# A four-layer graph network on one core: the same work in a new sequence, dense chunks placed 10, 5, 1, 5, 4 by stage

## The chip, the cores and the metric

The kernel runs on one core of a Trainium2 chip. The metric is the device time of one execution in microseconds (us). The engines are TensorE (PE, with its weight loads as PEld), VectorE (DVE), ScalarE (ACT), GpSimd (POOL) and the queue of SyncE (SP). They meet at semaphores only; each runs its own instructions in the order of the program.

## The reference

Four graph layers follow each other on 100000 nodes of 64 features with 25000 edges sorted by destination. Each layer normalizes, applies relu, and adds its result to `x`:

```python
h = jnp.maximum(_layernorm(x, axis=-1), 0.0)
x = x + _L0_gnn_ref(h, ...)   # weighted sum over edges, one 64x64 product
h = jnp.maximum(_layernorm(x, axis=-1), 0.0)
x = x + _L1_gnn_ref(h, ...)   # segment_sum(h[src] + edge_attr), then a two-layer MLP
h = jnp.maximum(_layernorm(x, axis=-1), 0.0)
x = x + _L2_gnn_ref(h, ...)   # relu(h @ W_self + mean(h[src]) @ W_neigh + bias)
h = jnp.maximum(_layernorm(x, axis=-1), 0.0)
x = x + _L3_gnn_ref(h, ...)   # four attention heads, and two hops of averaging
```

## The kernel before, in words

Two kinds of work share the engines. **Dense chunks** take every node as if it had no edge: 25 chunks of 32 columns of 125 nodes. A chunk is loaded into `din`, its statistics are taken on DVE, its first two of four units (8 columns each) are normalized on DVE and the others on ACT, PE transposes and multiplies (`dense_lin`), DVE adds the result into `dout` (`chunk_lin`). Then it is normalized again (`chunk_norm`), a product with relu runs on PE and ACT (`dense_relu`), DVE adds (`chunk_relu`), and SP stores it. **Edge work** treats the 25000 edges in five groups (`G` = 5) of 40 columns and five units. Per stage and group POOL gathers 40 times a column of source rows from the table `xt` into `Xs`, DVE takes statistics (`src_scales`) and normalizes the first units (`src_first`), PE and ACT form a linear product (`lin`), DVE sums edges of one destination by 64 scans (`scan`), and the rows of the destinations (`xd`, alternately `xdg` and `dbuf`) get the layer's result and are stored as the next table.

I number the stages 0 to 4, as `s_st` parts them. Stage 0 to 3 are the first to the fourth round over the groups, and a round of gathers begins only when the stage before is marked done (`mark("st")`). Stage 1 ends in `mlp`, stage 2 in `sage` (own rows through `tmpB`, sums through `tmpA`), stage 3 in scores (`take_scores`), and stage 4 gathers the hop's rows into `Y`, which was cleared before. In stage 4 DVE does the softmax, then the last chunks (`LAST_CHUNKS` = 5), then per group `messages`, `final_rows`, two scans; POOL scatters each group's rows to the output after the gathers.

The order of all this is written out by hand, once per engine. Three shared things tie it: the scratch `sm` of the statistics exists once, so statistics, the square root on ACT (`root`) and `scales` must follow each other before the next statistics; four PSUM banks (`ring`) pass results from PE to DVE in strict order, a fifth result waiting until the first is used; and the root stands in ACT's queue at a fixed place among normalizations and evacuations. In `dense_relu` that place is behind the first evacuation:

```python
for k in range(units + 2):
    if k == 2 and between:
        between()                      # a root of the next chunk
    if VU <= k < units:
        normed(dst, src, scales, UC * k, UC).then_inc(s_h, 1)
```

and in stage 2 the own rows of group g - 1 are finished after the scan of group g:

```python
add_positive(cols(Xs, g), GU)
scan(Y, g, True)
if 0 < g < G - 1:
    own_result(g - 1)
```

Of the kernel before, what the change touches and what calls it, by code (L numbers as in the profile page):

```python
# [25 lines left out]
P = 125  # L26
# [20 lines left out]
LAST_CHUNKS = NODES // DC - 4 * G  # L47
# [31 lines left out]
def gnn_kernel(nc, a, out):  # L79
# [82 lines left out]
    sm = sb("sm", [P, 6, GC])  # L162
# [163 lines left out]
    s_g1 = sem("hop_rows_stored")  # L326
    s_out = [sem("rows_scattered_{z}".format(z=z)) for z in "ab"]
# [59 lines left out]
    with nc.Block() as block:  # L387
# [3 lines left out]
        def _(sp):  # L391
# [85 lines left out]
            for g in range(G):  # L477
# [7 lines left out]
                next_chunk()  # L485
                if g < G - 1:
                    x_store(0, g, xd0[g % 2])
                dense_store()
# [3 lines left out]
            for g in range(G):  # L492
                for lo, hi in PARTS:
                    sp.dma_start(Y[lo:hi, g * GC:(g + 1) * GC, :], ea_v[lo:hi, g * GC:(g + 1) * GC, :]).then_inc(s_ea[g], 16)
            for g in range(G):
                next_chunk()
                if g > 0:
                    x_store(1, g - 1, xdg)
                    x_stored()
                    x_load(1, g)  # L500
                if g == G - 1:
                    x_store(1, g, xdg)
                    boundary_store(xt[1], bx)
                    x_stored()
                    x_load(2, 0)
                dense_store()
            dense_stored()
            x_load(2, 1, 1)

            for g in range(G):  # L510
                if g > 0:
                    x_store(2, g - 1, xd[(g - 1) % 2])
                    if g < G - 1:
                        x_stored()
                        x_load(2, g + 1, (g + 1) % 2)
            x_store(2, G - 1, xd[0])
# [4 lines left out]
            for g in range(G):  # L521
                next_chunk()
                sp.wait_ge(s_xa, see.add("xa"))
                x_load(3, (g + 1) % G)
                if g == G - 1:
                    hop_store(g)
                    boundary_store(gt, bs[:, 0, :])
                dense_store()
                if g < G - 1:
                    hop_store(g)  # L530
# [12 lines left out]
        def _(pool):  # L543
# [102 lines left out]
            for stage in range(1, STAGES):  # L646
# [6 lines left out]
                for g in range(G):  # L653
                    if stage < 4:
                        group(g, stage * G + g, s_gx, lambda t, s: gather(Xs_l[:, t, :], xt[(stage - 1) % 2], ROWS, rep_i_l, t, s))
                    else:
                        group(g, stage * G + g, s_gx, lambda t, s: gather(Y[:, t, :], gt, ROWS, rep_i_l, t, s))
# [12 lines left out]
        def _(pe):  # L670
# [34 lines left out]
            def ready(k, name):  # L705
                if k < VU:
# [35 lines left out]
            def lin(src, col, units, w, r, name="e"):  # L742

                for k in range(units + 1):
                    if k < units:
                        ready(k, name)
# [1238 lines left out]
```

## Time and profile before

| | |
|---|---|
| median of 3 runs | 2673.21 us (2671.39 to 2673.86) |
| profiled execution, its own time | 2669.49 us |
| its span, first to last instruction | 2667.9 us |
| busy: DVE, POOL, PE, PEld, ACT | 1814.1, 1542.3, 1250.7, 982.6, 934.0 us |
| mean granted TensorE clock | 0.708 of full speed |

Read the span as five stages between marks on DVE: stage 0 begins at 239.5 us after the set-up, the others at 746.6, 1192.2, 1557.4 and 2036.5 us. No engine is busy all the time; a stage is as long as the chain of waits between DVE, ACT and PE makes it, or as long as POOL's gathers.

### The profile page before, as it was taken

What the parts mean: (1) busy time and instruction counts of PE and PEld (TensorE: products, weight loads), DVE (VectorE), ACT (ScalarE), POOL (GpSimd) and SP (SyncE); (2) the same over time, 40 slices, a digit from 0 to 9 for tenths busy, and PEclk for the clock granted to TensorE, in tenths of its full rate; (3) what the DMA queues carried; (4) which work ended last, traced back from release to release, by engine and by line L of the source; (5) the groups of instructions that cost most, each with busy time, mean ns of one, the idle gap of its engine ahead of it and who ended that gap; (6) DMA issues with size and microseconds to landing.
All of it is one profiled execution on the core that took longest, in us unless ns stands there. A gap on an engine that the chain in (4) does not pass through costs nothing.

```text
span 2667.9 us, 26791 instructions
## 1 busy us (share of the span) xinstructions
PE 1250.7 (47%) x6540; PEld 982.6 (37%) x6540; DVE 1814.1 (68%) x7318; ACT 934.0 (35%) x2617; POOL 1542.3 (58%) x1451
## 2 busy tenths in 40 slices
PE   0474554454353565561245443644552355645530
PEld 0464444343342454441235443533541234323320
DVE  4688888889867766752568635576557755799970
ACT  0375353443332333331235333633452244200100
POOL 2777767772058775007777148774003777437776
PEclk9956787887776767775678775665665576877765
DMA  4311223231135133222012221321221022101110
GB/s 96 98 26 37 54 70 89 56 90 45 47 74 132 36 75 73 70 61 58 5 45 45 59 51 32 75 56 23 70 70 38 21 68 52 38 8 39 39 40 19
DMA packets 76078, 145.31 MB, mean 54 GB/s; under 512 B 43080, under 2 KB 53243, under 8 KB 67059
## 3 DMA queue, kind: packets, MB, share of 16 engines
q1 hardware_dynamic: 30801, 118.87, 18.0%
q0 software_dynamic: 45136, 24.90, 4.4%
q8 instruction: 48, 0.79, 0.1%
q14 instruction: 93, 0.76, 0.1%
HBM read 106.61 MB, written 64.65 MB: 64 GB/s over the span
## 4 chain that ended last, share of the span: by engine, by line
DVE 30%; POOL 26%; PE 15%; ACT 14%; issue 12%; DMA 2%; SPq 1%; DVEq 0%; ACTq 0%; POOLq 0%
POOL Xs L581 18%; DVE Y L1636 7%; POOL out L588 7%; ACT dbuf L1038 5%; DVE st L1522 5%; PE psT L716 4%; ACT Y L1038 3%; ACT HT L1020 2%; PE psM L760 2%; DVE dbuf L1552 2%; ACT tmpB L1038 1%; DVE dbuf L1555 1%; DVE tmpA L1464 1%; PE psO L738 1%; SPq L450 1%
## 5 line engine op out<-in xcount | busy, mean ns | idle before, releaser
L581 POOL DMA_INDIRECT Xs<-xt,rep_i x600 | 667.0, 1112 | 544.6 <-DMA xt<-bx 362.7
L1020 ACT ACTIVATE HT<-psT 128x500 f32<-128x500 f32 (+1 forms) x456 | 259.9, 575 | 860.3 <-PE psT L716 859.2
L716 PE MATMUL psT<-ident,dbuf 125*128 125x125 f32 x800 | 170.0, 367 | 502.9 <-DVE dbuf L1555 256.4
L581 POOL DMA_INDIRECT Y<-gt,rep_i x200 | 208.8, 1044 | 254.3 <-DVE mcol L1262 193.7
L716 PEld LDWEIGHTS psT<-ident,dbuf 125*128 125x128 f32 x800 | 127.5, 192 | 561.8 <-ACT dbuf L1038 295.3
L1636 DVE TENSOR_TENSOR_SCAN Y<-same,Y 125x40 f32<-125x40 f32 x1600 | 302.8, 274 | 1.5
L585 POOL DMA_INDIRECT Xs<-in_x,src_i x200 | 223.2, 1116 | 60.8 <-issue 60.8
L1030 ACT ACTIVATE sm<-sm,epsc 125x32 f32<-125x32 f32 (+2 forms) x88 | 28.1, 319 | 545.4 <-DVE sm L1529 545.4
L588 POOL DMA_INDIRECT out<-xdg,sct_i x120 | 132.3, 1102 | 102.6 <-DVE mcol L1262 66.4
L1522 DVE BATCH_NORM_STATS2 st<-Xs 125x6 f32<-125x64 f32 x800 | 103.2, 210 | 115.0 <-DMA Xs<-xt,rep_i 115.0
L716 PE MATMUL psT<-ident,Y 125*128 125x125 f32 x400 | 82.0, 348 | 199.9 <-DVE Y L1555 154.3
L738 PEld LDWEIGHTS psO<-BW,HT 128*125 128x125 f32 x1000 | 148.1, 214 | 13.7 <-ACT HT L1020 7.8
L738 PE MATMUL psO<-BW,HT 128*125 128x128 f32 x1000 | 149.5, 300 | 5.1 <-ACT HT L1020 4.9
L585 POOL DMA_INDIRECT xdg<-in_x,dst_i x120 | 120.4, 1003 | 51.9 <-issue 36.3
L760 PE MATMUL psM<-HT,BW 128*128 128x500 f32 x200 | 139.3, 786 | 7.5 <-ACT HT L1020 7.5
L716 PEld LDWEIGHTS psT<-ident,Y 125*128 125x128 f32 x400 | 57.6, 180 | 230.0 <-DVE Y L1555 157.1
L1038 ACT ACTIVATE dbuf<-din,n_dd 125x64 f32<-125x64 f32 x400 | 137.4, 430 | 0.0
L1038 ACT ACTIVATE dbuf<-dbuf,n_d 125x64 f32<-125x64 f32 x400 | 137.4, 430 | 0.0
L1038 ACT ACTIVATE Y<-Xs,n_e 125x64 f32<-125x64 f32 x360 | 123.7, 430 | 0.0
L1522 DVE BATCH_NORM_STATS2 st<-dbuf 125x6 f32<-125x64 f32 x880 | 114.0, 210 | 1.1
L588 POOL DMA_INDIRECT out<-dbuf,sct_i x80 | 90.8, 1135 | 24.7 <-issue 24.1
L1522 DVE BATCH_NORM_STATS2 st<-din 125x6 f32<-125x64 f32 x800 | 103.6, 210 | 0.5
(441 smaller groups left out, 3315.0 us busy)
## 6 DMA issues: line engine op xcount, KB each, us to landing
din<-in_x SPq DMA_DIRECT2D x25, 960.0 KB
out<-dbuf SPq DMA_DIRECT2D x50, 480.0 KB
xdg<-xt SPq DMA_DIRECT2D x16, 1200.0 KB
xt<-xdg SPq DMA_DIRECT2D x11, 1200.0 KB
Xs<-xt,rep_i POOLq DMA_INDIRECT x600
ea_s<-in_edge_attr SPq DMA_DIRECT2D x1, 6250.0 KB, 23.8
Y<-ea_s SPq DMA_DIRECT2D x5, 1200.0 KB
gt<-tmpA SPq DMA_DIRECT2D x5, 1200.0 KB
```

The source lines that it names most:

```text
L581: nc.gpsimd.indirect_dma_start(dst, None, table, bass.IndirectOffsetOnAxis(ap=index[:, t:t + 1], axis=0), bounds_check=highest[rows], oob_ ...
L585: nc.gpsimd.indirect_dma_start(dst, None, table, bass.IndirectOffsetOnAxis(ap=index[:, t:t + 1], axis=0)).then_inc(s, 16)
L588: nc.gpsimd.indirect_dma_start(table, bass.IndirectOffsetOnAxis(ap=index[:, t:t + 1], axis=0), src, None, bounds_check=highest[rows], oob_ ...
L716: last = nc.tensor.transpose(bank[:, q * P:(q + 1) * P], pairs(src, col + 2 * q), ident[0:P, 0:P])
L738: last = nc.tensor.matmul(bank[0:P, 128 * q:128 * q + 128], ht[:, q * P:(q + 1) * P], BW[:, w, :], start=False, stop=(stop and q == n - 1))
L760: nc.tensor.matmul(psM[(k - 1) % 2][:, 0:4 * P], BW[:, W_SELF, :], evacuated()[:, 0:4 * P], start=True, stop=True).then_inc(s_m, 1)
L1020: nc.scalar.activation(HT[:, k % 2, 0:n * P], psT[k % 2][:, 0:n * P], ACT.Copy).then_inc(s_ht, 1)
L1030: nc.scalar.activation(sm[:, 5, 0:n], sm[:, 2, 0:n], ACT.Sqrt, bias=epsc[:, 0:1], scale=1.0 / D).then_inc(s_std, 1)
L1038: last = nc.scalar.activation(dst(j), src(j), ACT.Relu, bias=scales[:, 0, j:j + 1], scale=scales[:, 1, j:j + 1])
L1522: last = v.bn_stats(st[:, j, :], x(j))
L1552: step(v.tensor_tensor(dst[:, 0:n, :], src[:, 0:n, :], wide(rows[:, 2, 0:n], n), ALU.subtract))
L1636: last = v.tensor_tensor_scan(rows[0:P, g * GC:(g + 1) * GC, f], same[:, g * GC:(g + 1) * GC], rows[0:P, g * GC:(g + 1) * GC, f], before, ...
```

## The change

The same operations are issued in another order on DVE, ACT, PE and SP. The scratch of the statistics becomes two (`sms`, slot 0 for dense inputs, destination rows and the boundary, slot 1 for the middle of a chunk and source rows), so that two sets of statistics can be open at once. The functions on DVE are split into a part for the statistics and one for the scales (`chunk_stats` and `chunk_scales`, `mid_stats` and `mid_first`, `src_stats` and `src_scales`). Chunks move: one dense chunk is now whole at the front of stage 2, which had none, and `LAST_CHUNKS` falls to 4. Two whole chunks stand ahead of the groups of stage 1. In stages 1 and 3 a chunk's relu part is taken behind the next group's source statistics. In stage 3 one chunk stands ahead of the groups, and all chunks of the stage end inside it. Stage 4's gathers wait for `Y` to be cleared group by group (`s_yz`), and `mark("st")` comes after the first of five memsets instead of the fifth. In the last groups of stages 2 and 3 all five units of the source rows are normalized on DVE.

```diff
-LAST_CHUNKS = NODES // DC - 4 * G
+LAST_CHUNKS = NODES // DC - 4 * G - 1
-    sm = sb("sm", [P, 6, GC])
+    sms = sb("sm", [P, 2, 6, GC])
+    def first_of(g):
+        return VU if g < G - 1 else GU
 # ACT
-            def relu(units, dst, src, name, scales, between=None):
+            def relu(units, dst, src, name, scales):
                 scales_of(name)
                 for k in range(units + 2):
-                    if k == 2 and between:
-                        between()
...
 # DVE
+            def whole_chunk(last=False):
+                chunk_lin()
+                mid_stats()
+                if not last:
+                    chunk_stats()
+                mid_first()
+                if not last:
+                    chunk_scales()
+                chunk_relu()
...
+            for c in range(2):
+                whole_chunk()
+                chunk_first()
+            for g in range(G):
+                src_stats(1, g)
+                if g > 0:
+                    chunk_relu()
+                    chunk_first()
+                src_scales()
...
             boundary_scales()
-            for g in range(G):
-                src_scales(2, g)
-                src_first(g)
-                if g == G - 1:
+            whole_chunk()
+            for g in range(G):
+                if g > 0:
                     own_result(g - 1)
                 own_scales(g)
-                if g == G - 1:
-                    own_first(g)
+                src_stats(2, g)
+                src_scales()
+                src_first(g, first_of(g))
                 add_positive(cols(Xs, g), GU)
                 scan(Y, g, True)
-                if 0 < g < G - 1:
-                    own_result(g - 1)
-                if g < G - 1:
-                    own_first(g)
                 scale_sums(g, s_hs)
...
             for g in range(G):
-                chunk_lin()
-                src_scales(3, g)
-                src_first(g)
-                take_scores(Sd, g)
-                mark("xa")
+                src_stats(3, g)
+                if g > 0:
+                    chunk_relu()
+                    chunk_first()
+                src_scales()
+                src_first(g, first_of(g))
                 if g < G - 1:
-                    chunk_norm()
+                    next_stats(g + 1)
+                    chunk_lin()
+                    next_first()
+                    mid_stats()
                 take_scores(S, g)
...
+            v.memset(Y[:, 0:GC, :], 0.0).then_inc(s_yz, 1)
+            mark("st")
+            for k in range(1, G):
+                v.memset(Y[:, k * GC:(k + 1) * GC, :], 0.0).then_inc(s_yz, 1)
 # PE, stage 2
+            dense_lin()
+            dense_relu()
             for g in range(G):
-                if g == G - 1:
+                if g > 0:
                     sage(GU)
-                lin(Y, g * GC, GU, W_SELF, BROW_L2)
-                if 0 < g < G - 1:
-                    sage(GU)
+                lin(Y, g * GC, GU, W_SELF, BROW_L2, first=first_of(g))
```

On DVE in stage 2, group 2 (its own rows are in `xdg`, those of group 1 in `dbuf`), before: from the scales of the own rows to the result of the group before.

```order
L1535 RECIPROCAL n_a<-sm 125x40
L1538 TENSOR_SCALAR n_a<-sm 125x40
L1539 SCALAR_TENSOR_TENSOR n_a<-sm,n_a 125x40
L1588 SCALAR_TENSOR_TENSOR Xs<-psZ,Xs 125x512
L1588 SCALAR_TENSOR_TENSOR Xs<-psS,Xs 125x512
L1588 SCALAR_TENSOR_TENSOR Xs<-psO,Xs 125x512 x2
L1588 SCALAR_TENSOR_TENSOR Xs<-psZ,Xs 125x512
L1636 SCALAR_TENSOR_TENSOR Y<-same,Y 125x40 x64
L1262 MEMSET mcol 125x1
L1588 SCALAR_TENSOR_TENSOR dbuf<-psS,dbuf 125x512
L1588 SCALAR_TENSOR_TENSOR dbuf<-psO,dbuf 125x512 x2
```

The same place in the program now, from the scan of group 1 on.

```order
L1675 SCALAR_TENSOR_TENSOR Y<-same,Y 125x40 x64
L1289 MEMSET mcol 125x1
L1593 TENSOR_TENSOR tmpA<-Y,invdeg 125x2560
L1617 SCALAR_TENSOR_TENSOR dbuf<-psZ,dbuf 125x512
L1617 SCALAR_TENSOR_TENSOR dbuf<-psS,dbuf 125x512
L1617 SCALAR_TENSOR_TENSOR dbuf<-psO,dbuf 125x512 x2
L1617 SCALAR_TENSOR_TENSOR dbuf<-psZ,dbuf 125x512
L1289 MEMSET mcol 125x1
L1551 BN_STATS st<-xdg 125x6 x40
```

The result of group 1's own rows (`dbuf`) now follows directly on the operand `tmpA` that it is made from, and group 2's statistics follow on it; before, a whole group of other DVE work lay between.

On DVE in stage 3, around the middle statistics of a chunk (`st<-dbuf`), before:

```order
L1522 BN_STATS st<-dbuf 125x6 x32
L1524 TENSOR_TENSOR sm<-st 125x32
L1525 TENSOR_TENSOR sm<-st 125x32
L1526 TENSOR_TENSOR sm<-st 125x32
L1528 SCALAR_TENSOR_TENSOR sm<-sm 125x32
L1529 TENSOR_TENSOR sm<-sm 125x32
L1535 RECIPROCAL n_d<-sm 125x32
L1538 TENSOR_SCALAR n_d<-sm 125x32
```

and now, from the same statistics to the scan:

```order
L1551 BN_STATS st<-dbuf 125x6 x32
L1553 TENSOR_TENSOR sm<-st 125x32
L1554 TENSOR_TENSOR sm<-st 125x32
L1555 TENSOR_TENSOR sm<-st 125x32
L1557 SCALAR_TENSOR_TENSOR sm<-sm 125x32
L1558 TENSOR_TENSOR sm<-sm 125x32
L1757 TENSOR_SCALAR S<-psO 125x32
L1757 TENSOR_SCALAR S<-psZ 125x32
L1757 TENSOR_SCALAR S<-psS 125x32
L1757 TENSOR_SCALAR S<-psO 125x32 x2
L1675 SCALAR_TENSOR_TENSOR Y<-same,Y 125x40 x64
```

The reciprocal, which needs ACT's root, stood right behind the statistics; now scores, the scan and the next chunk's statistics stand between the two.

## Rows read from the trace of the kernel before

**Rows 1.** The page, part 1: busy us, share of the span, instructions by engine.
```profile
PE 1250.7 (47%) x6540; PEld 982.6 (37%) x6540; DVE 1814.1 (68%) x7318; ACT 934.0 (35%) x2617; POOL 1542.3 (58%) x1451
```

**Rows 2.** Windows view, stage by stage: length, busy time by engine, PE clock, DMA share, GB/s.
```profile
239.50:746.60 507.10, 255.12 (x1476) 207.36 (x1476) 425.22 (x1736) 219.12 (x571) 291.68 (x262) 0.80 0.25 62
746.60:1192.20 445.60, 250.84 (x1218) 185.12 (x1219) 305.87 (x1252) 153.24 (x360) 231.10 (x200) 0.70 0.32 75
1192.20:1557.40 365.20, 147.89 (x1000) 131.26 (x998) 208.50 (x959) 132.41 (x354) 219.49 (x200) 0.72 0.19 42
1557.40:2036.50 479.10, 216.01 (x1041) 185.71 (x1041) 277.95 (x1316) 198.70 (x512) 216.37 (x200) 0.59 0.23 55
2036.50:2294.80 258.30, 124.02 (x542) 89.24 (x542) 159.05 (x609) 103.30 (x259) 199.76 (x192) 0.68 0.18 43
2294.80:2371.70 76.90, 50.98 (x186) 27.38 (x185) 71.63 (x198) 8.43 (x16) 9.04 (x9) 0.82 0.11 27
2371.70:2667.90 296.20, 100.59 (x441) 62.64 (x440) 207.31 (x653) 19.90 (x36) 224.06 (x201) 0.68 0.12 32
```

**Rows 3.** Windows view: one group in stages 3, 2, 0 and 1.
```profile
1702.70:1792.80 90.10, 45.90 (x216) 39.07 (x216) 56.85 (x277) 41.50 (x108) 69.99 (x67) 0.60 0.25 57
...
1314.80:1375.60 60.80, 26.41 (x190) 23.88 (x190) 40.21 (x179) 24.18 (x65) 47.44 (x44) 0.75 0.21 48
...
463.00:572.30 109.30, 55.21 (x324) 44.42 (x323) 92.04 (x376) 49.20 (x128) 85.53 (x79) 0.83 0.30 74
...
1052.70:1128.70 76.00, 44.39 (x221) 33.30 (x221) 55.52 (x221) 26.86 (x62) 0.00 (x0) 0.73 0.25 61
```

**Rows 4.** Timeline of DVE, stage 2: start, us, instruction, [idle before <- releaser].
```profile
1253.33 5.17 DVE L1522 BATCH_NORM_STATS2 st<-Xs 125x6 f32<-125x64 f32 x40 [42.03 <-DMA Xs<-xt,rep_i]
...
1487.68 5.17 DVE L1522 BATCH_NORM_STATS2 st<-Xs 125x6 f32<-125x64 f32 x40 [12.10 <-DMA Xs<-xt,rep_i]
```

**Rows 5.** Waits view of POOL: line, who was waited for, us, times, longest.
```profile
POOL out L588 <- DVE mcol L1262: 67.0, 2, 66.4
```

**Rows 6.** Timeline of ACT, `dense_relu`: the root, with the idle time before it.
```profile
797.28 0.32 ACT L1030 ACTIVATE sm<-sm,epsc 125x32 f32<-125x32 f32 x1 [3.79 <-DVE sm L1529]
```

**Rows 7.** Timeline of DVE, a whole chunk in stage 1.
```profile
783.50 0.22 DVE L1522 BATCH_NORM_STATS2 st<-dbuf 125x6 f32<-125x64 f32 x1
...
790.91 1.33 DVE L1555 SCALAR_TENSOR_TENSOR dbuf<-dbuf,n_d 125x512 f32<-125x512 f32 x2
...
808.94 0.69 DVE L1581 TENSOR_TENSOR dbuf<-dbuf,psS 125x512 f32<-125x512 f32 x1 [0.41 <-PE psS L768]
...
822.15 0.69 DVE L1581 TENSOR_TENSOR dbuf<-din,psS 125x512 f32<-125x512 f32 x1 [0.40 <-PE psS L738]
```

**Rows 8.** Timeline of DVE: a wait at stage 1's end, and one in stage 3.
```profile
1182.27 0.69 DVE L1581 TENSOR_TENSOR xdg<-xdg,psO 125x512 f32<-125x512 f32 x1 [14.89 <-DMA xdg<-xt]
...
1733.94 0.35 DVE L1535 RECIPROCAL n_d<-sm 125x32 f32<-125x32 f32 x1 [9.44 <-ACT sm L1030]
```

**Rows 9.** Timeline of DVE, end of stage 2: the operand and the last own result.
```profile
1533.99 2.82 DVE L1564 TENSOR_TENSOR tmpA<-Y,invdeg 125x2560 f32<-125x2560 f32 x1
...
1555.85 0.69 DVE L1588 SCALAR_TENSOR_TENSOR xdg<-psO,xdg 125x512 f32<-125x512 f32 x1 [1.70 <-PE psO L738]
```

**Rows 10.** Timeline of DVE: the first of five memsets of `Y`.
```profile
2023.09 2.19 DVE L1916 MEMSET Y<- 128x2560 f32 x1 [0.48 <-issue]
```

**Rows 11.** Timeline of DVE, stage 4: the softmax begins, the first chunk begins.
```profile
2064.93 0.26 DVE L1667 TENSOR_SCALAR W<-notlast 125x200 f32<-125x200 f32 x1
...
2111.39 1.29 DVE L1581 TENSOR_TENSOR dbuf<-din,psO 125x512 f32<-125x512 f32 x2
```

**Rows 12.** Timelines of DVE and POOL in stage 1, put in order of time.
```profile
841.68 2.83 DVE L1546 SCALAR_TENSOR_TENSOR tmpA<-tmpA,n_e 125x2560 f32<-125x2560 f32 x1
...
842.82 2.56 POOL L581 DMA_INDIRECT Xs<-xt,rep_i  x1 [0.31 <-issue]
...
851.28 8.82 POOL L581 DMA_INDIRECT Xs<-xt,rep_i  x1 [0.30 <-issue]
```

More of the change, by code:

```diff
@@ L823, in boundary_sage, with score @@
                 products(bank, evacuated(), W_NEIGH, 1).then_inc(s_o, 1)
-            def score(src, col, units, v, n=UC // 2, name="e"):
+            def score(src, col, units, v, n=UC // 2, name="e", first=VU):
                 for k in range(units + 1):
@@ L1042, in at, with lin @@
                 return lambda j: t[0:P, col + j, :]
-            def lin(units, dst, src, name, scales):
+            def lin(units, dst, src, name, scales, first=VU, root_at=None, n=0, slot=1):
                 scales_of(name)
                 for k in range(units + 1):
-                    if VU <= k < units:
+                    if k == root_at:
+                        root(n, slot)
+                    if first <= k < units:
                         normed(dst, src, scales, UC * k, UC).then_inc(s_h, 1)
@@ L1067, in relu, with mlp @@
                 see.add("o", units)
-            def mlp(units, n=UC // 2, between=None):
+            def mlp(units, n=UC // 2, root_at=None):
                 bank = evac(n)
                 for u in range(units):
-                    if u == 1 and between:
-                        between()
+                    if u == root_at:
+                        root(DC)
                     free[bank] = (s_m, see.value("m") + 2)
@@ L1108, in dense_lin, with dense_relu @@
                 lin(DU, at(dh), at(din), "dd", n_dd)
-            def dense_relu(between=None):
-                relu(DU, at(dh), at(dout), "d", n_d, between)
+            def dense_relu():
+                relu(DU, at(dh), at(dout), "d", n_d)
             def join():
@@ L1828, in _ @@
                     see.add("hv")
-                    edge_result(g)
-                    used(v.tensor_tensor(bx, bx, result()[0:P, 0:D], ALU.add))
-                    all_used()
-                    mark("xu")
-                    mark("st")
-                chunk_scales()
-                chunk_relu()
-                if g < G - 1:
-                    chunk_first()
+                edge_result(g)
+            used(v.tensor_tensor(bx, bx, result()[0:P, 0:D], ALU.add))
+            all_used()
+            mark("xu")
+            mark("st")
             def own_scales(g):
                 dve.wait_ge(s_xl[g % 2], 32 * ((G if g % 2 == 0 else 0) + g // 2 + 1))
-                dst_scales(xd[g % 2], n_a[g % 2])
+                stats("a", at(xd[g % 2]), GC)
+                scales("a", n_a[g % 2], GC)
+                first_units(tmpB[:, :, :], xd[g % 2], n_a[g % 2], "a")
             def own_result(g):
```

356 lines of the change are left out of this document (196 added, 160 removed).

## The prediction

> **What bounds the kernel now.** I read the page first. DVE is the busiest engine and is still idle for a third of the span [rows 1]. A new sequence removes no work, so all it can gain is idle time on the path; the question is whose. The windows by stage come next [rows 2]: DVE is busy 425 of 507 us in stage 0, 306 of 446 in stage 1, 209 of 365 in stage 2, 278 of 479 in stage 3, 159 of 258 from the mark of stage 4 to the first messages. POOL's 200 gathers take 216 to 231 us of busy time a stage, more with 0.3 us between two. Of a single group [rows 3] DVE works 92.0 of 109.3 us in stage 0, 55.5 of 76.0 in stage 1, 40.2 of 60.8 in stage 2 and 56.9 of 90.1 in stage 3. So stages 0, 1 and 3 are a chain DVE, ACT, PE and back, with DVE waiting in it, and stage 2 waits for gathers: DVE waits 42.0 us for the first and still 12.1 us for the last of five [rows 4]. At the end POOL's scatters have only two waits worth naming, 67.0 us together, nearly all before the first scatter [rows 5]; from then on 296 us pass, with 224 us busy in 201 instructions and the gaps between them [rows 2]. The end is the start of the first scatter plus 296 us.
>
> **The change part by part.** *One chunk alone.* Before, the relu product took 17.4 us from the end of its first units (790.91 + 1.33) to the end of the last add (808.94 + 0.69), and 3.8 us of it are ACT sitting in a root for the next chunk's statistics [rows 6, 7]. The two scratch slots let the root be asked for earlier. With the root ahead of the product I take 13.3 us. But the next statistics (5.1 us) now stand before the first units instead of under the product, so the chunk gains nothing: +5.1, -4.1, less 0.4 us of root wait. The input is also asked for earlier, 5.1 us after it was freed instead of 8.6; no row shows a wait for its load, so I bound it by 0 and the 3.5 us it comes earlier, and take 1. The chunk alone took 39.4 us, from its middle statistics at 783.5 to 822.8 [rows 7], and goes to about 40.9.
>
> *Stage 0.* 17.3 us of waiting a group [rows 3]. Two slots take three roots a group out of their place behind products, the relu comes 4 us sooner with DVE waiting for it most of that, and the linear result, now asked for before the scales, costs 1.5 us and the load 1.2. I leave 12 us: 5 us by four groups, the last one even. **-20.**
>
> *Stage 1.* Of 20.5 us waiting a group [rows 3] the chunk's products now run under the source statistics and the scan. What stays: 3 us for the relu, which PE starts only after the fifth MLP result has a bank, 3 for the root behind the MLP, 2.9 for the fifth result, small ones; 11.5 in all, a group of 67 us, -9 by three. The 14.9 us for the rows' load at the end vanish, since that load now has a whole group [rows 8]; what the last MLP shows there instead takes a part back, so I count -11 for the end and the last group without its chunk. The front has one chunk more alone: 111 us up to the first source statistics where there were 85, +26. **-12.**
>
> *Stage 2, where I expect a loss.* The own result of group g stands right behind `tmpA`, from which it is made. The end of this stage shows that price uncovered: `tmpA` ends at 1533.99 + 2.82 = 1536.8, the last own add at 1556.5, 19.7 us [rows 9]. PE can transpose the own rows early now, not so there, so I take 17.8 us (bounds 15.8 and 19.7). The own statistics no longer cover the linear product of the source rows either: 10.6 us after the first units for four units (chunk_first ends 2.5 us after the relu's last add at 809.6, the last add of the product at 822.8 [rows 7]), 3.1 for a fifth, 13.7, of which 3.4 are adds. A group is then 40.2 busy + 10.3 + 14.4 + 1.7 of roots = 66.6 us; the gathers come every 52 to 61 us and no longer bound it. The first gathers land 61 us after the mark as before (1253.3 - 1192.2) [rows 2, 4], with the chunk (41 us) and own scales (10) under that wait, 2 us for gathers it delays. The last source statistics start at 63 + 62.8 (the first group's scan is shorter) + 3 x 66.6 = 325.7; before, 1487.7 - 1192.2 = 295.5. The end behind them took 69.7 us and loses 12.3, as own statistics are done before and DVE makes all five units: 57.4. Sum 383 against 365. **+18**, and the chunk is paid in it.
>
> *Stage 3, the largest gain.* DVE works 56.9 of 90.1 us a group; its longest wait is 9.4 us for the root of the middle statistics, standing in ACT's queue behind the source rows' products [rows 3, 8]; another root waits behind the destination rows'. In the new order each has a score, a scan or another statistics between it and its use. I leave 4.9 us for the relu, 2.4 for the destination root, 2.2 and 1.7 for fifth results, about 11 in all: 67.3 us. Three such groups: -68. The front, 145.3 us from the mark at 1557.4 to the second group's source statistics at 1702.7, waits for the destination rows' load and for the first gathers, which land some 61 us after a mark [rows 4]; by the same pieces, with the first chunk now under those waits, I reach those statistics after about 132 us: -14. Four of five memsets leave the stage, 2.19 us and about 0.6 us to the next one each [rows 10], -11. ACT is busy 41.5 us and PE 45.9 us of such a group [rows 3], so neither bounds 67. **-94** (385 for 479).
>
> *Stage 4.* Before, 258.3 us to the messages: 28.4 of the rest of a chunk up to the softmax at 2064.9, 46.5 of softmax, and 183.4 of five chunks from 2111.4 [rows 2, 11]. Now 8.8 for four memsets, 46.5, and for four chunks 183.4 less one old period of 39.4, plus 1.2 to 1.5 on each of three: 148. Sum 203. The first final rows come 76.9 us later, at 280. But POOL must be through its gathers, which begin at the mark: 192 of them in the 258.3 us, and 8 more at 1.3 us give 269. Now two scans, a sum and an add of the messages fall on them. A long DVE instruction holds a gather: 2.56 us for 1.0 under a 2.83 us operation, 8.82 us where the scans of a first group begin [rows 12]. Two such scans add 15.6 us, the two others 3, the memsets between 0 and 8: 288 to 296, I take 292. POOL, not the messages, starts the scatters: 292 + 296 = 588 against 631.4. **-43.** Without that hold it would start at 280.
>
> The rule that speaks to this is in the Trainium skill, SBUF — State Buffer, section "Who interferes with whom": `tensor_tensor` contends only with GpSimd's reads, and descriptor generation, inferred there to need the write interface, is not stalled by it. The row disagrees with 2.56 us for 1.0, so I go by the row; by the page this stage would give 13 us more.
>
> The sum: -20 - 12 + 18 - 94 - 43 = -151. Against the profiled span of 2667.9 that is 2517, with its own time (1.6 us more) 2518; the median of the runs is 3.7 us above the profiled one, so **2522 us**.
>
> **The rivals.**
> *A, waits come back in stages 1 and 3.* PE's granted clock is 0.60 in stage 3's groups [rows 3]; if products run as slowly between shorter gaps, or one queue holds a root that I take as free, a group stays near 79 us. For: every product's latency is the same engine work. Against: the waits left are listed one by one and ACT is free at each. It halves stage 3's 68 and stage 1's 12 and some of stage 0: 2522 + 50 = 2572.
> *B, gathers are not held under the messages.* The 13 us of the rows are then had: 2509. For: whatever holds a gather in stage 1 was seen with its instructions, not with these. Against: they are of the same kinds [rows 12].
> *C, own results of stage 2 are hidden.* If PE and ACT had them before DVE asks, the stage would be bound by gathers: 295.5 + 57.4 = 353, 30 us less: 2492. Against: they need `tmpA`, the instruction just before.
> *D, slower.* The same place at a greater price: stage 2's four groups are serial through DVE, PE, ACT and DVE, and at the lower clock level PE's part grows; PE idles between, as it does in the tail of that stage [rows 9]. To eat 151 us each group would have to take 66.6 + 38 = 104 us. The bounds give at most 19.7 + 13.7 + 40 = 73 (2545). A time of 2690 needs more than any row shows.
> *E, no change*: DVE's busy time is the floor of each stage and could be reached already; excluded by the idle shares above unless gathers bound stages 1 and 3, which need 292 us where 434 and 385 are forecast.
>
> **How the numbers follow.** Forecast 0.50, A 0.25, B 0.10, C 0.06, D 0.05, E 0.04. The forecast's own bounds are stage 2's 15.8 to 19.7 (8 us), memsets (8 us), and a few us a group in fourteen groups (30 us). The range runs from C to just over A: 2488 to 2580. Faster by over 0.2% (5 us, about what can be told from no change) 0.93, within it 0.02, slower 0.05.
>
> **What would show it.** In the changed kernel's profile: marks about 487, 434, 383 and 385 us apart; the root waits of 9.4 and 5.1 us in stage 3 gone and groups there near 67 us; in stage 2 waits for PE of about 5 us before each own result and no wait for gathers after the first; gathers of 8 us under the first scans of stage 4's messages, and the first scatter right behind the last gather. I am wrong if groups of stage 3 stay above 80 us, if stage 2 grows by more than 35 us, or if DVE waits for chunk loads by several us each.

## The result, and the profile after

The changed kernel takes 2587.7 us, the median of 4 runs (2579.9 to 2596.5), against 2673.4 for the kernel before: a ratio of 0.968, 95% interval 0.964 to 0.972. It is faster by 86 us; I had forecast 151 us and a range that ends at 2580. The side was right, the size was not. The profiled execution took 2579.9 us, the shortest of the four, with a span of 2578.3.

Windows view of the changed kernel, stage by stage, to compare with [rows 2]:

```profile
238.70:741.50 502.80, 264.25 (x1476) 215.28 (x1476) 425.11 (x1734) 220.15 (x571) 298.09 (x262) 0.78 0.25 63
741.50:1207.85 466.35, 271.47 (x1260) 196.04 (x1261) 314.44 (x1298) 162.23 (x385) 229.95 (x200) 0.68 0.30 74
1207.85:1594.00 386.15, 160.34 (x1054) 144.28 (x1052) 226.62 (x1016) 133.99 (x351) 216.11 (x200) 0.71 0.19 43
1594.00:1983.60 389.60, 224.85 (x1085) 191.65 (x1085) 288.82 (x1404) 202.12 (x515) 218.61 (x200) 0.63 0.29 69
1983.60:2578.00 594.40, 238.81 (x1027) 154.11 (x1027) 405.06 (x1272) 101.95 (x236) 458.19 (x401) 0.69 0.13 34
```

Against the forecasts of 487, 434, 383, 385 and 588 us these are 503, 466, 386, 390 and 594: 16, 32, 3, 5 and 6 us over. So three quarters of the error is in stages 0 and 1. One group each of stage 0, of stage 1 (two that follow each other), of stage 2 and of stage 3, against [rows 3]:

```profile
325.07:432.34 107.27, 55.42 (x322) 43.84 (x322) 91.70 (x374) 49.45 (x128) 72.94 (x66) 0.82 0.29 71
...
929.36:1004.90 75.54, 54.95 (x222) 40.53 (x222) 55.24 (x221) 26.56 (x62) 59.70 (x53) 0.59 0.27 67
1004.90:1069.23 64.33, 40.05 (x224) 28.31 (x223) 55.14 (x222) 26.54 (x62) 29.23 (x24) 0.82 0.30 75
...
1369.62:1437.37 67.75, 27.13 (x190) 25.14 (x190) 40.96 (x179) 24.53 (x65) 52.53 (x50) 0.73 0.20 44
1780.70:1848.55 67.85, 45.34 (x217) 38.74 (x216) 56.29 (x276) 41.56 (x107) 52.93 (x49) 0.63 0.32 74
```

Stages 2 and 3 have the groups that were forecast (66.6 and 67.3). Stage 1 has two kinds of group with the same work, 75.5 and 64.3 us (the one after them takes 75.4 again). TensorE's granted clock, 0.59 and 0.82, goes with the length, and TensorE is busy 55 us in the one and 40 in the other with the same instructions.

The other surprise is at the front of stage 1. DVE's timeline (start, us, instruction, in brackets the idle time before it and what released it) shows the second front chunk's statistics waiting for their input, and SyncE's queue shows what was issued ahead of it:

```profile
810.80 4.15 DVE L1551 BATCH_NORM_STATS2 st<-din 125x6 f32<-125x64 f32 x32 [24.54 <-DMA din<-in_x]
```

```profile
765.47 3.26 SPq L414 DMA_DIRECT2D out<-dbuf  x4
768.83 6.24 SPq L498 DMA_DIRECT2D Y<-ea_s  x10
781.27 0.75 SPq L400 DMA_DIRECT2D din<-in_x  x2
```

The input buffer comes free at 781.2, with the last add of the linear product, and its load is issued at once; but ten loads of edge attributes, 6.25 MB, were issued just ahead of it. Elsewhere the same load is waited for 2.4 to 4.5 us, at nine places; all ten together are 49.9 us, where I had counted 1 us a chunk. That DVE would wait for chunk loads by several us each was one of the signs of being wrong that the prediction named.

In stage 4 the gathers were held where the prediction said. The rows are GpSimd's, around DVE's first-group scans (both 9.1 us, from 2217.3 and 2226.6) and the operation behind them, and its first scatter; the two rows of DVE stand ahead.

```profile
2217.34 9.10 DVE L1675 TENSOR_TENSOR_SCAN Xs<-same,Xs 125x40 f32<-125x40 f32 x64
2235.71 2.82 DVE L1593 TENSOR_TENSOR tmpA<-Y,invdeg 125x2560 f32<-125x2560 f32 x1
...
2217.68 1.05 POOL L592 DMA_INDIRECT Y<-gt,rep_i  x1 [0.30 <-issue]
2219.04 8.27 POOL L592 DMA_INDIRECT Y<-gt,rep_i  x1 [0.30 <-issue]
2227.61 8.92 POOL L592 DMA_INDIRECT Y<-gt,rep_i  x1 [0.30 <-issue]
2236.84 2.56 POOL L592 DMA_INDIRECT Y<-gt,rep_i  x1 [0.30 <-issue]
2239.70 2.43 POOL L592 DMA_INDIRECT Y<-gt,rep_i  x1 [0.30 <-issue]
...
2281.39 1.05 POOL L599 DMA_INDIRECT out<-xdg,sct_i  x1 [0.30 <-issue]
```

The first scatter stands right behind the last gather, 297.8 us after the mark (forecast 292), and 296.9 us of scatters follow (forecast 296).

### The profile page after: what moved, and what is told of

Its sections match the earlier page's. It is cut to its first block, busy times and chain, and to the rows that moved or that the text cites. A ratio compares the mean times of both kernels' runs of the same rounds, so it can differ in the third digit from the quotient of the medians.

```text
span 2578.3 us, 26754 instructions
## 1 busy us (share of the span) xinstructions
PE 1263.0 (49%) x6540; PEld 993.3 (39%) x6540; DVE 1818.9 (71%) x7324; ACT 919.6 (36%) x2569; POOL 1571.8 (61%) x1451
## 4 chain that ended last, share of the span: by engine, by line
DVE 32%; POOL 20%; PE 18%; ACT 12%; issue 11%; DMA 4%; SPq 1%; DVEq 0%; ACTq 0%; POOLq 0%
DVE Y L1675 9%; POOL Y L592 9%; POOL out L599 9%; DVE st L1551 7%; PE psT L728 5%; ACT dbuf L1056 4%; ACT Y L1056 3%; DMA din<-in_x 3%; ACT HT L1037 2%; PE psM L772 2%; DVE dbuf L1581 2%; PE psM L791 2%; POOL Xs L592 2%; DVE dbuf L1584 1%; PE psO L750 1%
## 5 line engine op out<-in xcount | busy, mean ns | idle before, releaser
L592 POOL DMA_INDIRECT Y<-gt,rep_i x200 | 232.2, 1161 | 167.3 <-DMA gt<-bs 106.7
L750 PEld LDWEIGHTS psO<-BW,HT 128*125 128x125 f32 x1000 | 154.3, 222 | 23.8 <-ACT HT L1037 17.5
L750 PE MATMUL psO<-BW,HT 128*125 128x128 f32 x1000 | 154.7, 307 | 15.0 <-ACT HT L1037 14.8
L1551 DVE BATCH_NORM_STATS2 st<-din 125x6 f32<-125x64 f32 x800 | 103.6, 208 | 49.9 <-DMA din<-in_x 49.9
L1610 DVE TENSOR_TENSOR dbuf<-dbuf,psO 125x512 f32<-125x512 f32 x55 | 37.7, 687 | 104.0 <-PE psO L780 102.8
L1056 ACT ACTIVATE Y<-Xs,n_e 125x64 f32<-125x64 f32 x312 | 107.2, 428 | 0.0
```

Source lines behind the costliest of these rows:

```text
L592: nc.gpsimd.indirect_dma_start(dst, None, table, bass.IndirectOffsetOnAxis(ap=index[:, t:t + 1], axis=0), bounds_check=highest[rows], oob_ ...
L750: last = nc.tensor.matmul(bank[0:P, 128 * q:128 * q + 128], ht[:, q * P:(q + 1) * P], BW[:, w, :], start=False, stop=(stop and q == n - 1))
L1056: last = nc.scalar.activation(dst(j), src(j), ACT.Relu, bias=scales[:, 0, j:j + 1], scale=scales[:, 1, j:j + 1])
L1551: last = v.bn_stats(st[:, j, :], x(j))
```

## The experiments

All edits are to the changed kernel. Times are compared with its 2587.7; since its own runs spread over 16 us, the stage lengths of the profiled executions are read beside them.

### The load ahead of the edge attributes

```
             sp.wait_ge(s_perm, 2)
-            for g in range(G):
-                for lo, hi in PARTS:
-                    sp.dma_start(Y[lo:hi, g * GC:(g + 1) * GC, :], ea_v[lo:hi, g * GC:(g + 1) * GC, :]).then_inc(s_ea[g], 16)
             for c in range(2):
                 next_chunk()
+                if c == 0:
+                    for g in range(G):
+                        for lo, hi in PARTS:
+                            sp.dma_start(Y[lo:hi, g * GC:(g + 1) * GC, :], ea_v[lo:hi, g * GC:(g + 1) * GC, :]).then_inc(s_ea[g], 16)
                 dense_store()
```

> Edit: the next chunk's input load stands ahead of the ten edge-attribute loads (6.25 MB) in SyncE's queue, nothing else. Theory L (the load of the second front chunk of stage 1 waits 24.5 us because it is queued behind those ten): the wait at that place falls from 24.5 to about 2.8 us as at every other chunk, stage 1 goes from 466 to about 444 us, the kernel is 20 to 22 us faster (about 2567). Rival G (the load is slow because the gathers and the destination rows' load share the DMA engines there): the wait stays above 15 us and the time falls by under 8 us. Rival P (TensorE's clock level takes the gain back by another phase): the wait goes, but a group of stage 1 grows from 64 to 75 us.

It took 2566.1 us (2563.0 to 2571.6), 21.6 less; the ratio to the kernel before is 0.961 (0.959 to 0.963). The wait of 24.5 became this:

```profile
789.13 4.15 DVE L1552 BATCH_NORM_STATS2 st<-din 125x6 f32<-125x64 f32 x32 [2.59 <-DMA din<-in_x]
```

Stage 1 took 449.1 us in its profile, its groups 75.5, 64.4 and 75.4 as before, so rivals G and P fall. Theory L holds for the wait, which is 22 us shorter. The stage in the profile is only 17 us shorter, where theory L had 22, for what now stands behind the ten loads waits in its turn: the next chunk's first result goes where the chunk before is being stored from, and this store was not done.

```profile
825.76 1.29 DVE L1611 TENSOR_TENSOR dbuf<-din,psO 125x512 f32<-125x512 f32 x2 [11.94 <-DMA out<-dbuf]
```

In the changed kernel DVE waited 3.2 us at this place, for TensorE.

### Two input buffers

```
-    din = sb("din", [P, DC, D])
+    dins = [sb("din", [P, DC, D]), sb("dim", [P, DC, D])]
...
-                if see.value("df") < CHUNKS: dense_load(see.value("df"))
+                if see.value("df") + 1 < CHUNKS: dense_load(see.value("df") + 1)
```

(Shortened: the first load issues two chunks, and each buffer has its own semaphore. Some scratch of the set-up phase moves into the second buffer to make room.)

> Edit: a second input buffer for the dense chunks, loads issued one chunk earlier; the edge-attribute loads stay where they are. Theory B (one buffer, freed by the last add of the linear product and wanted 5 us later for statistics, is what costs 2.5 to 4.5 us at eleven places and 24.5 at one, 49.9 us in all): all waits of the statistics for the load go, the time falls by 40 to 50 us, about 2540; of it 2.8 us a group in stage 0 (107.3 to about 104.5), 27 us in stage 1. Rival S (those waits cover a wait for the root or the product that would come out behind them): stage 0's groups stay within 1 us of 107.3 and the kernel gains under 30 us.

It took 2546.3 us (2544.4 to 2547.8), 41.4 less; ratio 0.952 (0.951 to 0.954). No statistics wait for an input any more. (The expectation speaks of eleven short waits; the trace has nine, and the sum of 49.9 us is right.) Stages 0 and 1:

```profile
239.30:732.20 492.90, 264.72 (x1476) 216.02 (x1476) 425.28 (x1734) 219.92 (x571) 301.15 (x262) 0.78 0.29 66
732.20:1171.10 438.90, 270.29 (x1260) 195.35 (x1261) 314.00 (x1298) 162.12 (x385) 232.18 (x200) 0.69 0.33 79
```

Stage 0 is 9.9 us shorter, its groups of 107.3 to 107.7 us now 105.0; stage 1 is 27.4 shorter. So 37 of the 65 us that the forecast missed are waits for the chunks' input. The rest of the waits, one in stage 2 and three in stage 4, gave nothing in the profile: DVE waits for the first gathers of stage 2 for 14.1 us where it waited 7.5, and the first scatter still stands right behind the last gather.

### Products under the scan, 20 and then 50

Groups of stage 1 at the two levels of the clock are looked at in slices: ahead of the scan, the gap under it, and the MLP; first the slow group, then the fast one.

```profile
945.00:955.00 10.00, 8.29 (x49) 7.35 (x47) 9.90 (x12) 7.42 (x20) 8.78 (x5) 0.76 0.30 106
955.00:966.70 11.70, 0.00 (x0) 0.00 (x0) 11.62 (x61) 0.00 (x0) 9.27 (x9) 0.57 0.03 6
966.70:1004.10 37.40, 33.80 (x127) 25.09 (x128) 21.21 (x93) 9.15 (x17) 29.18 (x28) 0.50 0.15 33
...
1029.00:1042.00 13.00, 0.64 (x6) 0.44 (x5) 12.96 (x65) 0.00 (x0) 9.69 (x9) 0.61 0.03 4
1042.00:1065.00 23.00, 19.23 (x108) 13.05 (x108) 19.47 (x92) 9.15 (x17) 0.00 (x0) 0.85 0.19 46
```

Under the scan TensorE has nothing to do, and its clock falls to the lower of its levels, 1.2 GHz (0.50), in both groups. In the slow group it stays there for the whole MLP, 33.8 us of products; in the fast one it is back at 2.4 GHz about 6 us after the MLP began, though TensorE's wait ahead of it was 12.7 us there and 12.2 in the slow group. So the gap brings the lower level, but how long that level lasts isn't told by the gap's length, and no run here shows what does. The edit puts products with an unread result into the gap, 20 and in the second run 50:

```
                 else:
                     boundary_sums(Y)
+                if g < G - 1:
+                    for k in range(20):
+                        nc.tensor.matmul(psM[0][0:P, 0:512], ones_b[:, :], parts_b[...], start=True, stop=True)
                 mlp(sums_at(1, g), Y, g * GC, GU)
```

> Edit: in the first four groups of stage 1 TensorE runs 20 extra products of 512 columns, whose result nobody reads, between the chunk's linear product and the MLP, in the 9 to 12 us in which it idles under the scan. Theory C (groups of stage 1 take 75.5 or 64.3 us by the level of TensorE's clock in which the MLP falls, mean granted clock 0.59 or 0.82, and the level falls while TensorE idles under the scan): with the gap filled the MLP runs at the upper level, groups of 75 go to about 64 to 66 us, -15 to -25 us, clock above 0.8 there. Rival N (the level isn't set by that gap): the groups stay 75 and 64, total within 5 us. Rival F (steady work makes the chip grant the lower level): all groups go to 75 us, +10 us or more.

> Edit: as the products under the scan before, but 50 of them, about 11 us at the upper level of the clock, so that TensorE works right up to the MLP (20 of them ran in 4.5 us and left 8.4 us of idleness). Theory C (the idle gap under the scan is what brings the lower level): MLPs run at the upper level, no group of stage 1 above 68 us, stage 1 down by 15 to 25 us. Rival N (the level follows its own course, whatever TensorE does in the gap): the groups go on as 75 and 64, and where the 50 products fall at the lower level, 21 us long, they push the MLP back by up to 10 us. Rival F (more work in a stretch brings the lower level): every MLP at the lower level, clock 0.5, groups of 75 us and more, +10 to +30 us.

With 20 products: 2586.9 us (2571.5 to 2593.5), no change, groups again 75.5 and 64.3. With 50: 2553.6 us (2546.5 to 2559.0), 34 less, ratio 0.955 (0.951 to 0.958). First the kernel with 20 (the products, the idleness that was left, the MLP), then the one with 50 (products, most of the MLP, and two groups):

```profile
954.80:959.40 4.60, 4.54 (x23) 2.67 (x21) 4.60 (x24) 0.00 (x0) 3.69 (x4) 1.00 0.04 7
959.40:967.70 8.30, 0.00 (x0) 0.00 (x0) 8.22 (x44) 0.00 (x0) 6.47 (x7) 0.79 0.04 5
967.70:1001.10 33.40, 29.84 (x108) 21.23 (x108) 19.45 (x91) 9.13 (x17) 26.09 (x25) 0.50 0.17 37
```

```profile
951.00:962.10 11.10, 11.06 (x53) 6.83 (x51) 11.10 (x57) 0.00 (x0) 8.66 (x9) 1.00 0.04 8
963.60:984.20 20.60, 17.02 (x109) 11.51 (x110) 19.61 (x91) 9.13 (x17) 16.32 (x15) 1.00 0.25 55
...
925.98:988.04 62.06, 51.07 (x272) 36.01 (x272) 55.25 (x221) 26.65 (x62) 49.57 (x42) 0.89 0.33 80
988.04:1050.28 62.24, 52.44 (x272) 37.14 (x272) 55.23 (x221) 26.53 (x62) 43.14 (x36) 0.86 0.32 79
```

Twenty products left 8.3 us of idleness and the clock fell all the same; fifty left 1.5 us and it didn't. Theory C holds, and rivals N and F fall: TensorE does more work, the MLP at twice the rate of the slow group, and the three groups take 62.1, 62.2 and 62.4 us. Stage 1 went from 466.3 to 435.4 us. (Stage 4 was 9 us longer in that one execution; I have no reason for it.)

The two levels can also set two executions of the same work apart. In the profile of the run on the scans below, stage 1 took 478.6 us, 12.3 more than in the profiled execution of the changed kernel. Its four groups took 63.5, 64.3, 75.5 and 64.1 us, which is 267 in all as in the changed kernel (52.0, 75.5, 64.3 and 75.4), but the end took 75.9 for 63.2, with its MLP at the lower level. The four runs of the changed kernel stand in two pairs, 2580 and 2582, 2593 and 2596, about as far apart. That this is the cause of their spread isn't shown: the unprofiled runs have no stages on record, the kernel with its gaps filled still spreads over 12 us, and the one with two input buffers, its gaps unfilled, over 3.

### Roots inside the MLP

```
-                    mlp(GU, root_at=3)
-                    root(DC, 0)
+                    mlp(GU, root_at=2)           # and root(DC, 0) at unit 4
```

> Edit: ScalarE takes the two chunk roots at units 2 and 4 of the MLP instead of at unit 3 and behind its end. Theory M (in a slow group of stage 1 the MLP itself, 6.67 us a unit, sets the end, and of the 13.6 us DVE waits for roots only the 2.8 us in which TensorE waits for a bank are on the path): a group of 75.5 goes to about 72.7, one of 64.3 to about 62, -8 us over the stage. Rival Q (the two root waits are the path): a group of 75.5 goes to 62 to 64 us, -20 us or more.

It took 2573.7 us (2565.6 to 2576.7), 14 less; ratio 0.962 (0.959 to 0.965). One slow and one fast group:

```profile
996.15:1068.91 72.76, 53.57 (x220) 39.84 (x220) 55.26 (x221) 26.26 (x62) 34.80 (x30) 0.61 0.27 67
1068.91:1129.21 60.30, 39.55 (x225) 27.78 (x224) 54.80 (x221) 26.83 (x63) 0.00 (x0) 0.84 0.30 77
```

72.8 for 75.5 and 60.3 for 64.3: for the slow group theory M (72.7), while the fast one gained 4 us for the 2 that M gave it. The slow group's root waits of 3.9 and 9.7 us look like the loss in the waits view. The edit takes the first away and brings the second to 7.5, yet the group is only 2.7 us shorter, as the longest wait for a result of the MLP grows from 2.2 to 5.7 us. With TensorE at the lower level, the MLP sets the end. Stage 1 as a whole took 464.7 us in this profile, only 1.6 less than the 466.3, because its slow groups fell elsewhere (60.9, 60.4, 72.8, 60.3, and an end of 75.5). Against the profile with the same phase (63.5, 64.3, 75.5, 64.1 and 75.9) it is 13 us shorter, where M gave 8.

### Stage 2: source statistics first

Shortened: several calls stand on one line, and ScalarE's roots move to match.

```
             for g in range(G):
+                if g > 1:
+                    src_stats(2, g); own_result(g - 1); own_stats(g)
+                    src_scales(); src_first(g, first_of(g)); own_first(g)      # own_scales(g) in two
+                else:
...
                 add_positive(cols(Xs, g), GU)
```

> Edit: in groups 2 to 4 of stage 2 the source rows' statistics stand ahead of the own result of the group before, and the own statistics ahead of the source scales, with ScalarE's roots moved to match. Theory O (the own result of the group before stands right behind the sums it is made from, and its first wait of 5.1 us and the waits of 0.4 for roots are uncovered latency): a group goes from 67.6 to about 61.5 us, three of them, stage 2 from 386 to about 368, -16 to -19 us. Rival W (TensorE's and ScalarE's own work of a group is then the path): the waits move from the own result's first unit to the linear product's, the group stays above 66 us, -5 us at most. Rival X (the gathers bind): DVE waits for gathered rows before groups 2 to 4, gain under 10 us.

It took 2558.4 us (2553.3 to 2572.6), 29 less; ratio 0.959 (0.955 to 0.963); of it 21 us are in stage 2, 365.1 for 386.2. A group, and what DVE waits for in it:

```profile
1381.33:1436.60 55.27, 20.10 (x126) 18.29 (x125) 40.59 (x179) 17.12 (x45) 43.26 (x40) 0.72 0.24 52
```

```profile
DVE st L1558 <- DMA Xs<-xt,rep_i: 12.8, 1, 12.8
DVE Xs L1624 <- PE psO L750: 3.9, 2, 2.4
DVE dbuf L1624 <- PE psO L750: 3.1, 1, 3.1
```

The own result had cost more than theory O gave it: without it the groups come down to 52 to 55 us and DVE waits for gathers again, up to 12.8 us. The gain in the stage, 21 us, is above O's 16 to 19, and the wait that rival X named is there as well; it came only after the gain. The rest of the kernel is 6 us shorter in this profile, 4 of them in stage 1, which the edit doesn't touch; this part I don't count as its gain.

### A root put back behind products in stage 3

```
-                    src_lin(g, VU, 3, GC, 0)     # the root at unit 3
+                    src_lin(g)
+                    root(GC, 0)
```

> Edit: in stage 3 ScalarE takes the root of the next destination rows behind all five units of the source rows' linear product, where the old order had such roots, instead of at its fourth; nothing else. Theory R (stage 3's gain comes from the roots that no longer stand behind products in ScalarE's queue): the wait of DVE for that root grows from 2.7 us by 5 to 7 us and a group from 67.7 to 73 to 75 us, stage 3 +20 to +30 us. Rival D (the gain comes from the chunk's pieces lying between the scans and scores, and the root has slack): groups stay within 1.5 us of 67.7.

It took 2621.3 us (2613.6 to 2623.3), 34 more; ratio 0.981 (0.978 to 0.984). One group, and the wait:

```profile
1813.95:1888.95 75.00, 44.88 (x218) 37.94 (x217) 56.27 (x277) 41.53 (x107) 57.11 (x53) 0.61 0.29 67
```

```profile
DVE n_a L1565 <- ACT sm L1048: 10.3, 1, 10.3
```

Before the edit this wait was 2.7 us. Stage 3 is 30 us longer, its three full groups 75.0, 75.0 and 74.9 us. One instruction of 0.3 us in another place of ScalarE's queue is worth 7.2 us a group: theory R. It carries a third of what stage 3 gained a group, 22.3 us; the other two thirds weren't taken apart.

### The scan's initial value

```
-                    before = rows[0:P, g * GC - 1, f:f + 1] if g > 0 else 0.0
+                    before = rows[0:P, g * GC - 1, f:f + 1] if g > 0 else start   # zero[:, :] in stage 4
```

> Edit: the two first scans of stage 4 take their initial value from a tile of zeros instead of an immediate zero, as the scans of all later groups take it from a tile. Theory H (a first-group scan, 9.1 us, holds a gather on GpSimd's queue for 8 to 9 us; a later group's, 12.8 us, does not): the two gathers of 8.27 and 8.92 us become ones of 1.0 to 1.6 us, the last gather ends 13 to 15 us earlier, the scans take 12.8 us each, and the first scatter starts with DVE's first final rows, which come 7 us later than now, about 5 us earlier than now: 5 us faster. Rival R (any run of scans holds a gather; the later ones do not only because no gather is left then): the two rows stay at 8 us or more, and the time rises by 0 to 7 us.

The median was 2589.2 us (2567.5 to 2590.5), no measurable change. In its profile stage 4 was 5 us shorter, and stage 1, which the edit doesn't touch, was the one of 478.6 us, so the gain of 5 us can't be seen in the median. The first of the two scans (12.80 and 12.78 us, from 2230.6 and 2243.5), a gather under it, and the first scatter:

```profile
2230.57 12.80 DVE L1676 TENSOR_TENSOR_SCAN Xs<-same,zero,Xs 125x40 f32<-125x40 f32 x64
...
2240.48 1.08 POOL L593 DMA_INDIRECT Y<-gt,rep_i  x1 [0.30 <-issue]
...
2290.35 1.05 POOL L600 DMA_INDIRECT out<-xdg,sct_i  x1 [14.06 <-DVE mcol L1290]
```

Theory H holds by its rows: the same scan, with its initial value from a tile, takes 12.8 us instead of 9.1 and holds no gather. The first scatter comes 293 us after the mark instead of 297.8, now 14 us behind the last gather, since DVE is what it waits for.

### One chunk at the front instead of two

```
-LAST_CHUNKS = NODES // DC - 4 * G - 1
+LAST_CHUNKS = NODES // DC - 4 * G
...
-            for c in range(2):                    # the front of stage 1, on each engine
+            for c in range(1):
```

> Edit: one dense chunk at the front of stage 1 instead of two, and five behind the softmax of stage 4 instead of four; everything else as in the changed kernel. Theory V (a chunk at the front stands alone: 40 us, and this one 24.5 more for its input, while in stage 4 a chunk under the gathers costs only what it comes out behind them): stage 1 is 64 us shorter, stage 4's first final rows come about 38 us later and are then behind the last gather by 26 us, so the whole is about 38 us faster. Rival Z (the wait for the input stays and only moves to the first group; stage 4 takes the whole chunk): stage 1 is 40 us shorter, stage 4 38 longer, within 5 us of the changed kernel.

It took 2579.2 us (2575.8 to 2582.9). That is 8.5 less, within the spread of the changed kernel, and the two profiled executions differ by 2 us the other way. Theory V missed, by 30 us, and rival Z is nearer. The wait for the input didn't go, it moved to the only front chunk:

```profile
811.08 4.15 DVE L1551 BATCH_NORM_STATS2 st<-din 125x6 f32<-125x64 f32 x32 [25.57 <-DMA din<-in_x]
```

Stage 1 was 34 us shorter (432.4; its first group, now with the waits of a full one, took 59.7 where it took 52.0) and stage 4 34 us longer (628.3). So in the profiled executions a chunk costs in stage 4 what it costs at the front.

### Together

Two input buffers, 50 products, roots inside the MLP, stage 2's statistics first and the scan from a tile in one kernel; then the same with 40 unread products ahead of the fifth score unit in stage 3.

> Edit: five edits of the runs before in one kernel: the second input buffer, 50 products under the scans of stage 1, the two roots inside the MLP, stage 2's statistics first, the scan initial from a tile in stage 4. If each holds its own stretch and they add up: stage 0 about 493 us, stage 1 about 399 (front 109, groups 51 + 3 x 59 to 62, end 62), stage 2 about 365 (then bound by gathers, 54 to 56 us a group), stage 3 390, stage 4 about 582: 2470 us. If one takes from another (a clock level given back in the next stage, gathers held elsewhere), 2490 to 2510.

> Edit: the combined kernel, and in stage 3 40 more unread products ahead of the fifth score unit of the destination rows, where TensorE waits 11.7 us for DVE under the scan. If the lower level there (0.5 in 35 of 68 us) costs what it cost in stage 1: the products run at the upper level and groups of stage 3 fall from 67.8 to 62 to 64 us, -15 to -20 us against the combined kernel. If the gap is too long for 40 products, or they run at the lower level (17 us) and delay the scores: 67.8 or up to 5 us more a group, 0 to +20 us.

The first took 2476.6 us (2475.7 to 2477.8), ratio 0.927 (0.925 to 0.928); the second 2471.0 (2466.5 to 2474.4), ratio 0.925 (0.924 to 0.927). The stages of the first:

```profile
238.00:729.50 491.50, 264.74 (x1476) 217.01 (x1476) 424.79 (x1733) 220.12 (x571) 301.83 (x263) 0.78 0.27 66
729.50:1137.70 408.20, 285.70 (x1460) 201.31 (x1461) 314.12 (x1298) 162.34 (x385) 241.23 (x200) 0.80 0.35 85
1137.70:1502.20 364.50, 165.14 (x1054) 148.63 (x1052) 225.02 (x1010) 133.84 (x351) 218.02 (x200) 0.73 0.20 45
1502.20:1892.10 389.90, 225.03 (x1085) 191.30 (x1085) 289.28 (x1407) 202.25 (x515) 222.63 (x200) 0.63 0.29 69
1892.10:2475.50 583.40, 237.00 (x1027) 152.12 (x1027) 412.62 (x1275) 101.95 (x236) 441.91 (x401) 0.70 0.13 33
```

Forecast 493, 399, 365, 390 and 582: the parts add up, but for 9 us in stage 1. Its four runs lie within 2 us of each other, where the changed kernel's spread over 16. In stage 3 the filling raised the mean clock of a group from 0.63 to 0.77 and brought less than forecast:

```profile
1698.77:1764.49 65.72, 51.23 (x259) 40.80 (x258) 56.20 (x278) 41.43 (x107) 51.40 (x48) 0.77 0.33 77
```

Two us a group (67.7 before), where I had expected 4 to 6. DVE still waits in it, longest 2.7 us for the relu and 2.2 for a root, so the lower level there was mostly not what the group waited for. The 5.5 us between the medians are at the edge of what these runs tell. Against the changed kernel the second one is 117 us faster, and 201 us faster than the kernel before.

## Why the prediction was right and wrong

*What bounds the kernel, and where a sequence can gain.* Right. Stages 0, 1 and 3 were chains with DVE waiting in them; one root in another place moves stage 3 by 30 us.

*One chunk alone.* The relu term was right: 13.2 us from the end of the first units to the last add (754.7 to 767.9) against 13.3. The term that failed is the load, "bound it by 0 and the 3.5 us it comes earlier, and take 1". The bound came from how much sooner the load is wanted, but the price also depends on what is queued ahead of it. It measured 2.4 to 4.5 us at nine places and 24.5 at the tenth, and 10.6 of it in stage 0's four groups.

*Stage 0, forecast -20, measured -4.* The group took 107.3 instead of 104. The root waits of 15.3 us a group did go; in their place DVE waits 9.2 us for the relu's units and 2.9 for the load. Two buffers bring the group to 105.0, so the load was 2.3 us of the 3.3. The last us isn't the relu: the 12 us that I left, less 1.5 for the linear result and 1.2 for the load, hold 9.3 for it. It lies in the linear result, 2.2 us for 1.5, and in pauses under the waits view, 1.3 us, for which I had no term. Four such groups are 14 of the 16 us; the last group, which I had even, took 2 us more.

*Stage 1, forecast -12, measured +21.* The front took 135.9 us up to the source statistics instead of 111: 24.5 and 2.8 us of waits for loads, where I had counted 2. That is 25 of the 32 us. The other 7 are the groups: I forecast one length, 67 us, from a group whose granted clock was a mean, 0.73 [rows 3], where there are two. The three groups took 75.5, 64.3 and 75.4 us, 14 more than three of 67; the first group and the end gave 7 of that back, so that the stretch behind the front is 330 us where I had 323. What I missed is not the idleness under the scan, which the old order had too. This is TensorE's first product behind a scan there:

```profile
1084.82 0.69 PE L733 MATMUL psZ<-parts_b,ones_b 128*125 128x512 bf16 x1 [11.27 <-DVE xdg L1581]
```

It is that in the old order most of the MLP ran ahead of this gap, and the new order puts all of it, TensorE's heaviest work, right behind. The median is nearest to rival A's 2572, but not for A's reason: A had the clock in view and put most of its 50 us in stage 3, whose groups came out as forecast.

*Stage 2, forecast +18, measured +21.* Right: 67.7 us a group against 66.6, with a first wait of 5.1 us for the own result, as expected, and no wait for gathers after the first. That the price was a choice of order is shown by the run that moves the statistics: 21 us back.

*Stage 3, forecast -94, measured -89.* Right: 67.8 against 67.3. The root waits of 9.4 and 5.1 us are gone, and one of 2.7 for the next destination rows has come, where I left 2.4.

*Stage 4, forecast -43, measured -37.* The mechanism was right in its main parts: held gathers, and a first scatter right behind the last gather. Its start was not: the gathers began 4.6 us after the mark and not at it, as they wait for the last boundary row to be stored; that is most of the 6 us. Rival B, gathers that are not held, is refuted by the rows of 8.27 and 8.92 us. On the rule from the Trainium skill (SBUF — State Buffer, section "Who interferes with whom"), by which `tensor_tensor` does not stall descriptor generation, the trace again disagrees: a gather under a `tensor_tensor` of 2.82 us took 2.56 us for 1.0. (The row that the prediction set against this rule was one of `scalar_tensor_tensor`; this one is of the operation itself.) The hold isn't one of every scan, as the scan from a tile shows.

*The sum.* 16 + 32 + 3 + 5 + 6 are 62 us in the profiled execution. The median stands 7.8 us above its time where I took 3.7, which makes the 66 between 2522 and 2588. Of the 66, the waits for inputs are 37, as two buffers show. Rival D's bound of 2545 is a few us off its own terms (6.8 us a group in three or four groups give 2542 to 2549); nothing rests on it.

## What to carry to other kernels

When a load is moved or added, list what stands ahead of it in its queue, in bytes, and ask when its buffer comes free. Here one buffer, wanted 5 us after it was freed, cost 2.4 to 4.5 us at nine uses, and 24.5 at the one with 6.25 MB ahead of it; what is moved behind such a burst waits in its turn. When an order puts TensorE's work right behind a long stretch of DVE's in which TensorE idles, forecast it at both levels of the clock, not at their mean. And before you shorten the longest wait in a list, ask what DVE would wait for next without it: taking 6.1 us of root waits out of a slow group gained it 2.7 us.

## What the runs showed of the hardware

- TensorE's clock: idle for about 12 us, it fell to 1.2 GHz, and stayed there through 37 us of MLP in two groups; in a third, behind the same gap, it was back at 2.4 GHz after about 6 us. Idle for 8.3 us, it fell and stayed low the same way; kept at work and idle for only 1.5 us, it stayed at 2.4 GHz. 200 products whose result nobody reads, 50 in each of four gaps, made the kernel 34 us faster.
- A run of 64 scans of 40 elements with an immediate initial value took 9.1 us and held a gather for 8 to 9 us. With the initial value from a tile it took 12.8 us, and gathers under it took 1.0 to 1.1 us.
- A load of 1 MB issued right behind 6.25 MB of other loads on the same queue was there 29.5 us after its issue; issued ahead of them, 7.5 us after.
